# Order of the node stage's work on TensorE: the product of layer 0 first, the additions of s1 between two sets of transpositions

**Trace summary.** How to read it: one execution, slowest core, us unless ns; L and a number is a source line. 1 busy time by engine, 2 the same in 40 slices (tenths; PEclk the granted TensorE clock), 3 DMA queues, 4 the chain that set the end, 5 groups by cost and what they waited for, 6 DMA issues and landing times. The chain is left out here.

```text
span 2995.1 us, 68851 instructions
## 1 busy us (share of the span) xinstructions
PE 2439.1 (81%) x14998; PEld 2030.7 (68%) x14998; DVE 2291.4 (77%) x9604; ACT 1788.1 (60%) x4904; POOL 2388.4 (80%) x2287
## 2 busy tenths in 40 slices
PE   2320888888886688888888579999999999999997
PEld 1110777767775477777777468888888888888886
DVE  7980455545553699999999469999999999999998
ACT  1210444444443344444444358888888888888888
POOL 6766677778886588888888478888888888888887
PEclk9999999999998799999999889999999999999999
DMA  5870678878886355554555466666666666666664
GB/s 210 352 314 4 156 190 196 199 185 202 200 200 164 70 86 83 84 85 82 86 84 84 42 180 219 217 221 218 219 216 218 216 221 220 218 217 217 218 218 162
DMA packets 401150, 521.96 MB, mean 174 GB/s; under 512 B 174667, under 2 KB 256849, under 8 KB 401105
## 3 DMA queue, kind: packets, MB, share of 16 engines
q1 hardware_dynamic: 317936, 453.21, 46.6%
q0 software_dynamic: 81536, 67.80, 16.8%
q10 hardware_dynamic: 1632, 0.46, 0.1%
HBM read 263.43 MB, written 257.40 MB: 174 GB/s over the span
## 5 line engine op out<-in xcount | busy, mean ns | idle before, releaser
L1364 PEld LDWEIGHTS pair<-n1w,n_x1T 128*128 128x128 f32 x2352 | 363.9, 191 | 72.5
L1364 PE MATMUL pair<-n1w,n_x1T 128*128 128x192 f32 (+2 forms) x2352 | 405.8, 322 | 0.0
L1422 ACT ACTIVATE n_x<-n_y,n_shift,n_rstd 128x160 f32<-128x160 f32 x784 | 344.0, 509 | 101.9 <-POOL n_shift L1313 101.8
L584 POOL DMA_INDIRECT d_agg<-total,rows x196 | 313.5, 1600 | 101.2 <-issue 47.7
L930 POOL DMA_INDIRECT d_agg<-g_total,g_rows x196 | 316.3, 1614 | 88.3 <-issue 68.7
L1364 PE MATMUL pair<-n0w,n_xT 128*128 128x160 f32 (+3 forms) x2352 | 367.6, 306 | 1.6 <-ACT n_xT L1413 1.6
L1311 POOL TENSOR_TENSOR n_rstd<-n_var,n_half 128x8 f32<-128x8 f32 (+1 forms) x199 | 323.9, 1628 | 40.0 <-DVE n_var L1463 37.8
L1431 ACT ACTIVATE n_res<-n_z,n_shift,n_rstd 128x160 f32<-128x160 f32 x784 | 346.5, 531 | 2.7 <-POOL n_shift L1313 2.7
L1364 PEld LDWEIGHTS pair<-n0w,n_xT 128*128 128x128 f32 x2352 | 330.1, 192 | 12.8 <-ACT n_xT L1413 2.4
L1326 POOL TENSOR_TENSOR n_b<-n_b,n_x 128x640 f32<-128x640 f32 x196 | 302.7, 1544 | 15.4
L1472 DVE SCALAR_TENSOR_TENSOR n_y<-pair,n_a,n_b 128x160 f32<-128x160 f32 x784 | 246.9, 378 | 72.7 <-PE pair L1364 67.0
(11 more groups left out here) (199 smaller groups left out, 6509.1 us busy)
## 6 DMA issues: line engine op xcount, KB each, us to landing
d_agg<-zero SPq DMA_DIRECT2D x196, 384.0 KB
n_s<-d_agg SPq DMA_DIRECT2D x196, 384.0 KB, 3.4
d_agg<-zero SPq DMA_DIRECT2D x98, 644.0 KB, 3.5
n_s<-d_agg SPq DMA_DIRECT2D x196, 322.0 KB, 3.3
n_x<-in_x SPq DMA_DIRECT2D x196, 320.0 KB, 3.0
out<-n_res SPq DMA_DIRECT2D x196, 320.0 KB, 2.2
d_ybase<-yb SPq DMA_DIRECT2D x98, 160.0 KB
g_yb<-d_ybase SPq DMA_DIRECT2D x98, 160.0 KB, 2.2
```

The costliest lines, as they stand in the source:

```text
L584: pool.indirect_dma_start(t["agg0"], at, total[:, q.h, j, :], None, compute_op=ALU.add).then_inc(s[f"sc{q.h}"], 16)
L1364: return pe.matmul(o[:, d, c0:c0 + width], xTs[:, chunk * P:chunk * P + P], w[:, at:at + width], start=start, stop=stop, skip_group_check= ...
L1422: ins = act.activation(x1[:, q.h3, j, :], y[:, q.h, j, :], ACT.Identity, bias=shift[:, q.h, J + j:J + j + 1], scale=rstd[:, q.h, J + j:J + ...
```

**Timings so far.**

| | before |
|---|---|
| median of three runs | 2989.03 us |
| profiled execution, its own time | 2996.89 us |
| its span in the trace | 2995.1 us |
| busy over the span: PE, DVE, ACT, POOL | 81%, 77%, 60%, 80% |
| busy in the 300 us from 2000: PE, PE's weight loads, DVE, ACT, POOL | 292.45, 248.26, 272.48, 266.74, 268.14 us |
| granted clock of TensorE there | 1.00 |
| transpositions of x1, of x, five of each per pass, mean | 282 and 273 ns |
| additions of s1, four per pass, mean | 487 ns |
| products of layer 0 and of layer 1, twelve matmuls each per pass, mean | 306 and 322 ns |
| norm0 (n_x), gates, norm1 (n_res), four of each per pass, mean | 509, 342, 531 ns |
| the root (n_rstd) on GpSimd, mean | 1628 ns |

**Computes.**

```
# layer 0: product of x with block weights (Wsc0, Wsc1), plus alpha times the aggregate, plus x
x1  = layernorm(x + (x @ Wsc) * a + alpha * agg_out)
# layer 1: product of x1 with block weights (sc_ws, sc_wv), plus the aggregate
pre_s = x1_s @ sc_ws * a + o_s
pre_v = x1_v @ sc_wv * a + o_v
gated = sigmoid(pre_s[:, 64:96])[:, :, None] * pre_v
out = layernorm(x1 + concat(silu(pre_s[:, :64]), gated))
```

**Change tried.** TensorE's pass before was: transpose x1 of group p + 2; product of layer 0 for p + 4; transpose x of p + 5; add s1 and then product of layer 1 for p + 2. After, it is: product of layer 0 for p + 4; transpose x1 of p + 2; add s1 for p + 2; transpose x of p + 5; product of layer 1 for p + 2. The function that did the last two is split in two, and each wait goes with the work that needs it. The instructions, their number and their operands are the same; no other engine's program is changed.

```diff
-                def product1(q):
-
-                    pe.wait_ge(s["x1Tc"], q.g + 1)
+                def seed1(q):
+
                     pe.wait_ge(s[f"s1in{q.h}"], (q.u + 1) * 16)
                     if not first(q, 2):
                         pe.wait_ge(s["z"], q.g - 1)
                     for d in range(2):
                         pe.matmul(pres[q.h][:, d, :], ident[:, :], rows(s1[:, q.h, 2 * d:2 * d + 2, :]), start=True, stop=False,
                                   skip_group_check=True)
+
+                def product1(q):
+
+                    pe.wait_ge(s["x1Tc"], q.g + 1)
                     blocks(pres[q.h], x1T, k["n1w"], AGG1, True).then_inc(s["pre"], 1)
 
-                passes(pe, NGROUPS, [(2, turn_x1), (4, product0), (5, turn_x), (2, product1)])
+                passes(pe, NGROUPS, [(4, product0), (2, turn_x1), (2, seed1), (5, turn_x), (2, product1)])
```

**Predicted.** The prediction took a loop between engines (norm0, x1's transpositions, layer 0's product, y, moments, root) to bound the node stage at 6.31 us per pass; falling to 6.11 gives 0.20 x 196 = 39 us, so 2950 us, range 2926 to 2980.

**Outcome.** New time over old: 0.9875, so faster.

The time after is 2958.09 us, median of five runs (2939.31 to 2966.15), against 2989.03 before. The ratio, estimated from all runs of both kernels and not from the two medians, is 0.9875, 95% interval 0.9826 to 0.9925, a gain of 0.75 to 1.74%. Single runs lie up to 18 us apart before and 27 us after, so the traces' node stages are compared as well. Counted from TensorE's first transposition of x to the end of the span, the stage takes 2995.1 - 1733.08 = 1262.0 us before and 2937.5 - 1720.33 = 1217.2 us after: 44.8 us less, 0.23 us for each of the 196 passes. The other 12.8 us by which the profiled spans differ come from the stages ahead of it, which the change doesn't touch.

The account below looks back on a forecast made before the run.

Parts of the forecast that it names:

- a few waits come back: Node stage after the change: with four engines so close, some waits return, making VectorE's about 6.05 us 6.11 per pass.
- GpSimd's 6.0 us: Node stage: POOL (GpSimd), with norm0, gates and root in turn, needs about 6.0 us per pass.
- The risk named: Transposition of x waits for ACT's copy of x1T: a stall of 0.5 us or more gives 3012 us; slower 0.05.
- The sum: Whole node stage: 0.20 us per pass x 196 passes = 39 us saved, giving 2950 us.
- the term: The forecast's one saving, in the node stage: steady pass from 6.31 to 6.11 us, 0.20 x 196 = 39 us.

**Why the prediction was right.**

The forecast was 2950 us with a range of 2926 to 2980; 2958.09 was measured, 31 us below the kernel before where 39 were forecast.

- **What bounded the kernel before.** The forecast read a loop across engines from the timeline: norm0 (ACT), transpositions of x1 and layer 0's product (TensorE), y and moments (VectorE), root (GpSimd), and the next norm0 but one, 12.76 us for two passes; two mean passes are 12.64. Taking TensorE's wait for norm0 out of this loop is the main cause of the gain, and it was tested. Two spare transpositions per pass, put between norm0 and that product in the old kernel, made its node stage 20.2 us longer; the same two ahead of the wait for norm0 left it at 1260.2 us against 1262.0. The place of work in the loop counted, not its amount. The size fits a loop over two passes as well: the spares put 0.22 us between norm0 and the product, half of that in each of 196 passes is 21.6 us.
- **What the change takes out.** The product was to follow layer 1's product directly instead of standing 0.82 us behind norm0's end. The trace after has it start at 2401.83 and norm0 at 2401.58, side by side. VectorE's wait for this product, 29.4 us in 700, is gone from the list, and the chain that ended last went from 12% TensorE and 18% VectorE to 0% and 36%.
- **What bounds then.** The forecast put VectorE at 6.05 us per pass and, with a few waits come back, 6.11; from root to root the trace shows 6.11. That it is VectorE was shown by shortening it: with the moments of y taken over 80 of 160 features the node stage fell from 1217.2 to 1194.1 us, 0.12 us per pass. That it isn't TensorE, which the profile shows busy 99% of the time, was shown by adding to it: one more transposition per pass, 0.11 us, left the stage at 1217.2 us. The 0.06 us of waits come back had no row behind them. What came back is mainly the turn of the hardware loop on VectorE, 10.0 / 115 = 0.09 us per pass, in passes in which VectorE had stood waiting for TensorE before; so the hit to the hundredth is partly luck.
- **TensorE's own pass.** The forecast took it at 5.93 us, 6.31 less its wait for norm0. In the trace after its passes without a wait take 5.98 or 5.99 us, so the slack beside VectorE was 0.12 us and not 0.18. The Trainium skill, Perfetto Trace Analysis, section Identifying the Most-Contended Engine, uses the weight loads' busy share for how close TensorE is to its roofline, and not that of the matmuls. In this trace the matmuls' 99% do overstate it a little, as 5.99 of 6.11 us is 98%; the weight loads' 86% has to be held against the 88% (351.12 of 400 us) that they reach where TensorE never waits. GpSimd's 6.0 us wasn't tested; at half the moments of y it kept up with 5.99 in the mean.
- **The risk named.** The transposition of x must wait for ACT's copy of x1T, with only the additions of s1 between them. The forecast counted on a stall of at most 0.2 us per pass, absorbed by TensorE's slack. There was none: the copy ends 0.40 us ahead of the transpositions of x, which start 1.29 us after the additions as the next matmuls did before the change. The slack of 0.12 us wouldn't have absorbed 0.2, so this reasoning was not put to the test. With the product moved but the additions left where they were, the weight loads waited 1.08 us per pass for that copy and the kernel took 3136 us. With the additions moved and the product left, it took 3089 us, by a loop of 6.80 us through norm0 and the copy of xT. So the gain belongs to the two moves together.
- **The size.** The sum was 39 us. The node stage in the two traces gave 44.8 us, the medians 31 us, and the ratio's interval covers 22 to 52 us. The node stage began at 1714.4 to 1742.1 us in the traces of eight kernels that share all code ahead of it, so the untouched stages move a single run by as much as the gain. The medians don't show that the term was mis-sized; the 0.20 us per pass of the sum stands against 0.21 from root to root and 0.23 over the whole stage.

What stays open: how the single old pass divided between the loop, VectorE's turn of the hardware loop and TensorE's own work, and whether GpSimd alone could go below 5.99 us.

**What to carry to other kernels.**

When all engines are nine tenths busy, follow one piece of work round the engines until it meets itself, and divide the loop's length by the passes that it spans: if that is the pass you measure, take something out of the loop by starting independent work ahead of the wait, not by making an engine faster. To test it, add the same spare work once inside and once outside the suspected loop, and compare the cost with what the trace shows that it added, divided by the passes. When two uses of one buffer stand in the same engine's order, see what lies between them before moving anything: here the filler that left had to be replaced by another, or the kernel lost 4.7%.

**What the runs showed of the hardware.**

TensorE's matmuls were busy 397.48 of 400 us with 0.12 us per pass of 6.11 still free, and 400.00 with one transposition more per pass at no cost in time; in the same two kernels its weight loads were busy 342.63 and 350.93 us. Without a wait, one more transposition took 0.11 us of TensorE's pass, where its matmul is listed at 273 ns and its weight load at 141. Weight loads show a gap of 0.18 us behind the additions of s1, in matmuls that follow each other without one, whether ACT's copy had ended 0.4 or 2.1 us before. A turn of the hardware loop cost VectorE about 0.5 us every six passes (10.0 us in 19 turns), 10.0 / 115 = 0.09 us per pass once it was the bound. GpSimd shows the same ahead of n_al, 9.3 us in 19 turns.
